# Tiles of 32 queries of four heads, with scores first in TensorE's slot and penalties and exponentials ahead of the other copies on ScalarE

### What is the reference?

```python
def reference(x, ctx_1024, g_xattn, g_ffn, Wq, Wk, Wv, W_proj, b_proj, kernel, input_scale, kernel_scale, bias):
    # x, ctx_1024: (32, 256, 512) f32; Wq, Wk, Wv: (16, 512, 64); W_proj: (1024, 512); kernel: (512, 512) bf16
    index, memory = _layernorm(x), ctx_1024
    q = jnp.einsum('bte,hed->bhtd', index, Wq)
    k = jnp.einsum('bse,hed->bhsd', memory, Wk)
    v = jnp.einsum('bse,hed->bhsd', memory, Wv)
    scores = jnp.einsum('bhtd,bhsd->bhts', q, k) * 64 ** (-0.5)
    scores = jnp.where(jnp.tril(jnp.ones((256, 256), bool)), scores, -inf)
    thresh = jax.lax.top_k(scores, 25)[0][..., -1:]
    att = jax.nn.softmax(jnp.where(scores >= thresh, scores, -inf), axis=-1)
    out = jnp.einsum('bhts,bhsd->bhtd', att, v).transpose(0, 2, 1, 3).reshape(32, 256, 1024)
    x = x + jnp.tanh(g_xattn[0]) * (out @ W_proj + b_proj)
    y = fp8_gemm(_layernorm(x).astype(bf16), kernel)      # values rounded to float8_e4m3, sums in f32
    return x + jnp.tanh(g_ffn[0]) * (y.astype(bf16) + bias)
```

### What was edited?

A tile now holds 32 queries of each of four heads, so that it takes two pairs of heads for eight tiles `j` = 0 to 7 of 32 to 256 columns. They are dealt to two units: tiles 7, 0, 3, 4 (576 columns) to the even one, tiles 6, 1, 5, 2 (576 columns) to the odd one. Each score product writes 32 partitions. The tile of 32 columns (`SHORT`) finds its 25th largest value as the eighth largest of the negated scores, which ScalarE copies to `short_neg`. q and k are projected two pairs ahead, and four of them are kept. V is applied, and heads are copied and split, for two pairs at once. TensorE begins a slot with the scores. ScalarE begins one with the copy of the scores and the penalties, then empties the q and k bank, and makes the exponentials ahead of the copies of heads, V and turned probabilities. The diff, cut to its core:

```diff
@@ -49,13 +48,22 @@
-S_AT = {3: 0, 0: 256, 1: 320, 2: 448}
-P_AT = {3: 0, 0: 256, 1: 384, 2: 512}
-BANK_AT = {3: 0, 0: 256, 1: 0, 2: 128}
-TILES = (3, 0, 1, 2)
-SIDE = {3: 0, 0: 0, 1: 1, 2: 1}
-S_LEN, P_LEN, BANK0 = 640, 768, 320
-WIDTH = {j: ROWS * (j + 1) for j in TILES}
+ROWS = 32
+HALVES = (((7, 0), (3, 4)), ((6, 1), (5, 2)))
+TILES = tuple(a + b for a, b in HALVES)
+WIDTH = {j: ROWS * (j + 1) for j in range(8)}
+SIDE = {7: 0, 0: 0, 3: 1, 4: 1, 6: 0, 1: 0, 5: 1, 2: 1}
+BANK_AT = {7: 0, 0: 256, 3: 0, 4: 128, 6: 0, 1: 256, 5: 0, 2: 256}
+HALF_LEN = ((288, 288), (320, 352))
+HALF_AT = ((0, 288), (576, 896))
+S_LEN, R_LEN, P_LEN = 1248, 576, 768
+S_AT = {j: HALF_AT[b][h] + BANK_AT[j] for b in range(2) for h in range(2) for j in HALVES[b][h]}
+P_AT = {j: 384 * h + BANK_AT[j] for b in range(2) for h in range(2) for j in HALVES[b][h]}
+R_AT = {7: 0, 3: 256, 4: 384, 6: 0, 1: 224, 5: 288, 2: 480}
+SHORT = 0
...
@@ -64,18 +72,19 @@
            ("qk", 1), ("v", 0, 1),
            ("qk", 2), ("tx", 0), ("tx", 1),
            ("qk", 3), ("v", 1, 0),
-           ("qk", 4), ("v", 1, 1),
-           ("qk", 5), ("tc", 0), ("tc", 1), ("ft",), ("qk", 6),
+           ("qk", 4), ("tc", 0), ("tc", 1),
+           ("qk", 5), ("v", 1, 1), ("ft",),
            ("fm", 0), ("fm", 1),
-           ("qk", 7)]
+           ("qk", 6), ("qk", 7)]
+V_SLOTS = {0: (0, 0), 1: (0, 1), 3: (1, 0), 5: (1, 1)}
 G_PER_IT = len(G_ORDER)
-G_BEFORE = 2 * TT + 1
+G_BEFORE = 2 * TT + 2
 PEELED = 2
 def half_of(h):
-    return slice(h * ROWS, (h + 1) * ROWS)
+    return slice(h * HD, (h + 1) * HD)
 def static(it):
...
@@ -358,7 +386,7 @@
             def project_qk(it, p):
-                nxt = (p + 1) % PAIRS
+                nxt = (p + 2) % PAIRS
                 bank = general(it, ("qk", p))
                 if static(it) and it == 0 and nxt % 2 == 0 and nxt > 0:
...
@@ -401,28 +429,34 @@
             def score(it, p):
                 u = PAIRS * it + p
-                if not has_unit(it, p + 1) or p == 0:
-                    pe.wait_ge(g_free, g_before(it) if p == 0 else g_count(it, ("qk", p - 1)))
+                b = p % 2
+                if b == 0:
+                    pe.wait_ge(g_free, g_before(it) if p == 0 else g_count(it, ("qk", 5 if p == 6 else p - 1)))
                 if has_unit(it, p - 1):
                     pe.wait_ge(scores_copied, 2 * u)
                 pe.sem_inc(pe_passed, 1)
                 for n in range(2):
                     for half in range(2):
-                        j = TILES[n] if half == 0 else TILES[3 - n]
+                        j = HALVES[b][half][n if (b, half) != (0, 1) else 1 - n]
                         at, w = BANK_AT[j], WIDTH[j]
-                        for h in range(2):
-                            mine, dst = half_of(h), half_of(h ^ SIDE[j])
-                            nc.tensor.matmul(ps_s[half][dst, at:at + w],
-                                             q_pair[mine, p % 2, j * ROWS:(j + 1) * ROWS], k_pair[mine, p % 2, 0:w],
+                        for h in range(4):
+                            mine, group, pair = half_of(h % 2), h ^ SIDE[j], (p - b + h // 2) % 4
+                            nc.tensor.matmul(ps_s[half][group * ROWS:(group + 1) * ROWS, at:at + w],
+                                             q_pair[mine, pair, j * ROWS:(j + 1) * ROWS], k_pair[mine, pair, 0:w],
                                              start=(n == 0), stop=False)
                 for half in range(2):
-                    pair = TILES[2 * half:2 * half + 2]
+                    pair = HALVES[b][half]
                     first, second = ((BANK_AT[j] + WIDTH[j]) // ROWS - 1 for j in pair)
                     blocks = ps_s[half][:].rearrange("p (b s) -> p b s", s=ROWS)
-                    for h in range(2):
-                        mine, dst = half_of(h), half_of(h ^ SIDE[pair[0]])
-                        last = nc.tensor.matmul(blocks[dst, first:second + 1:second - first, :], ident16[mine, mine],
-                                                causal[mine], start=False, stop=True)
+                    at, mask = slice(first, second + 1, second - first), causal[:, 0:2, :]
+                    gap = slice(first + 1, P // ROWS * 2) if b == 1 else None
+                    for h in range(4):
+                        mine, group = half_of(h % 2), h ^ SIDE[pair[0]]
+                        dst, one = blocks[group * ROWS:(group + 1) * ROWS], ident16[mine, h % 2 * HD:h % 2 * HD + ROWS]
+                        if gap:
+                            nc.tensor.matmul(dst[:, gap, :], one, causal[mine, 2:2 + gap.stop - gap.start, :],
+                                             start=False, stop=False)
+                        last = nc.tensor.matmul(dst[:, at, :], one, mask[mine], start=False, stop=True)
                     last.then_inc(scores_done, 1)
             def turn_prob(it, p, lag):
...
@@ -446,19 +481,21 @@
             def times_v(it, p, lag):
                 u = PAIRS * it + p - lag
-                pair = (p - lag) % PAIRS
-                pe.wait_ge(turned_copied, 2 * u + 2)
+                pe.wait_ge(turned_copied, 2 * u + 4)
                 if has_unit(it, p - lag - 1):
-                    pe.wait_ge(head_copied, u)
-                blocks = prob_t[:].rearrange("p (b t) -> p b t", t=ROWS)
-                for chunk, js, slot in ((0, (0, 1), 0), (0, (2, 3), 2), (1, (2, 3), 4)):
-                    for h in range(2):
-                        cols = slice((pair % 4) * P + h * HD, (pair % 4) * P + (h + 1) * HD)
-                        dst = ps_x[half_of(h), 256 + js[0] * ROWS:256 + (js[1] + 1) * ROWS]
-                        first, second = (2 * (slot + n) + (h ^ SIDE[j]) for n, j in enumerate(js))
-                        last = nc.tensor.matmul(dst, v_half[:, pair // 4, chunk, cols],
-                                                blocks[:, first:second + 1:second - first, :],
-                                                start=(slot < 4), stop=(slot != 2))
+                    pe.wait_ge(head_copied, quads(it, p - lag))
+                for n in range(2):
+                    pair = (p - lag + n) % PAIRS
+                    for chunk, group, t0 in ((0, 0, 0), (0, 1, P), (1, 2, P)):
+                        for h in range(2):
+                            cols = slice((pair % 4) * P + h * HD, (pair % 4) * P + (h + 1) * HD)
+                            c, j = 2 * n + h, 4 if group else 0
+                            one, two = c ^ SIDE[j], c ^ SIDE[j + 2]
+                            probs = bass.AP(prob_t[:].tensor, group * 4 * P + one * ROWS,
...
@@ -515,44 +552,42 @@
             pe.wait_ge(c_split, 1)
             pe.wait_ge(w_split, 2)
             project(ps_g[0], "k", ct_hi, ct_lo, 0, T).then_inc(g_full, 1)
+            pe.wait_ge(g_free, 2 * TT)
+            project(ps_g[1], "q", xt_hi, xt_lo, 1)
+            project(ps_g[1], "k", ct_hi, ct_lo, 1, T).then_inc(g_full, 1)
             def body(it, parity):
                 first_bank[0] = g_first(it, parity)
                 for p in range(PAIRS):
-                    if p < 6 and has_unit(it, p + 1):
-                        project_qk(it, p)
-                    if has_unit(it, p - 3):
-                        times_v(it, p, 3)
                     if has_unit(it, p):
                         score(it, p)
-                    if p == 7 and has_unit(it, p + 1):
+                    if p < 6 and has_unit(it, p + 2):
                         project_qk(it, p)
-                    if has_batch(it, 0):
-                        if p in (0, 1):
-                            project_v(it, 0, p)
-                        if p in (3, 4):
-                            project_v(it, 1, p - 3)
+                    if p == 7 and has_unit(it, 8):
+                        project_qk(it, 6)
+                    if has_unit(it, p - 5):
+                        project_out(it, p, 5)
+                    if p % 2 == 0 and has_unit(it, p - 4):
+                        times_v(it, p, 4)
+                    if p in V_SLOTS and has_batch(it, 0):
+                        project_v(it, *V_SLOTS[p])
                     if has_batch(it, 1):
                         if p == 2:
                             turn_x(it, 0)
                             turn_x(it, 1)
-                        if p == 5:
+                        if p == 4:
                             turn_c(it, 0)
                             turn_c(it, 1)
+                        if p == 7:
+                            project_qk(it, 7)
                     if has_batch(it, -2):
                         if p == 6:
                             ffn(it, 0)
                             ffn(it, 1)
-                    if p < 7 and has_unit(it, p - 2):
-                        turn_prob(it, p, 2)
-                    if has_unit(it, p - 4):
-                        project_out(it, p, 4)
-                    if p == 7 and has_unit(it, p - 2):
+                    if has_unit(it, p - 2):
```

(122 more changed lines are left out.)

109 lines of the change are left out of this document (58 added, 51 removed).

### Where does the old version spend its time?

How to read it: one execution, slowest core, us unless ns; L and a number is a source line. 1 busy time by engine, 2 the same in 40 slices (tenths; PEclk the granted TensorE clock), 3 DMA queues, 4 the chain that set the end, 5 groups by cost and what they waited for, 6 DMA issues and landing times.

```text
span 2448.9 us, 68366 instructions
## 1 busy us (share of the span) xinstructions
PE 2250.7 (92%) x19937; PEld 1924.0 (79%) x19968; DVE 2224.9 (91%) x11307; ACT 1724.5 (70%) x5302; POOL 1773.5 (72%) x2767
## 2 busy tenths in 40 slices
PE   6979999999999999999999999999999999999994
PEld 5768878788787888878788787887888888788882
DVE  6998999989999999999999999999999999999994
ACT  5756777776777776767777777776777777777773
POOL 4556777767777777777777777777777777677775
PEclk8999999999999999999999999999999999999996
DMA  4221222222222222222222222222222222222221
GB/s 146 99 100 54 95 89 89 78 97 79 97 88 88 79 96 80 96 80 96 79 90 86 97 79 97 79 88 89 96 80 87 87 89 87 92 84 89 77 79 69
DMA packets 80977, 215.71 MB, mean 88 GB/s; under 512 B 7088, under 2 KB 13872, under 8 KB 80560
## 3 DMA queue, kind: packets, MB, share of 16 engines
q10 hardware_dynamic: 35712, 130.04, 16.1%
q1 hardware_dynamic: 44848, 80.62, 9.8%
HBM read 189.66 MB, written 20.97 MB: 86 GB/s over the span
## 4 chain that ended last, share of the span: by engine, by line
PE 47%; DVE 27%; ACT 10%; issue 8%; POOL 7%; ACTq 1%; DMA 0%; DVEq 0%; POOLq 0%; another core or an unknown queue 0%; SPq 0%
PE ps_g L355 19%; DVE rest L794 12%; DVE top L789 11%; PE ps_g L380 9%; PE ps_y L480 6%; PE ps_x L459 4%; PE ps_s L415 4%; PE ps_t L436 2%; POOL prob L962 2%; DVE bn L803 1%; POOL prob L917 1%; ACT prob L602 1%; ACT prob L613 1%; ACT prob_t L621 1%; PE ps_g L388 1%
## 5 line engine op out<-in xcount | busy, mean ns | idle before, releaser
L789 DVE MAX8 top<-rest 128x8 f32<-128x256 f32 (+3 forms) x3072 | 759.2, 308 | 0.0
L917 POOL TENSOR_SCALAR prob<-prob,row_inv 128x256 f32<-128x256 f32 (+3 forms) x1024 | 412.3, 423 | 477.6 <-DVE row_inv L772 476.1
L794 DVE MATCH_REPLACE8 rest<-top,rest 128x256 f32<-128x256 f32 (+3 forms) x2048 | 609.5, 308 | 0.0
L613 ACT ACTIVATE prob<-prob,max_bias 128x256 f32<-128x256 f32 (+3 forms) x1024 | 428.3, 427 | 224.3 <-POOL prob L962 224.3
L962 POOL TENSOR_TENSOR prob<-scores,prob 128x320 f32<-128x320 f32 x512 | 438.6, 877 | 77.2 <-ACT prob L602 77.1
L566 ACT COPY qk_pair<-ps_g 128x512 f32<-128x512 f32 x256 | 150.3, 587 | 350.8 <-PE ps_g L355 348.5
L480 PE MATMUL ps_y<-w_out,head_hi 128*128 128x512 f32 x1024 | 381.9, 413 | 6.4 <-DVE res L871 4.5
L789 DVE MAX8 top<-scores 128x8 f32<-128x256 f32 (+3 forms) x1024 | 258.8, 312 | 130.9 <-ACT scores L590 127.8
L355 PE MATMUL ps_g<-xt_hi,wq_hi 128*128 128x256 f32 x1024 | 303.3, 296 | 74.2 <-ACT dense L685 34.1
L602 ACT ACTIVATE prob<-scores,thr_bias 128x256 f32<-128x256 f32 (+3 forms) x1024 | 356.9, 430 | 12.7 <-DVE thr_bias L798 12.5
L355 PE MATMUL ps_g<-ct_hi,wk_hi 128*128 128x256 f32 x1024 | 295.5, 289 | 19.8 <-POOL ct_lo L936 19.8
(11 more groups left out here) (106 smaller groups left out, 5747.5 us busy)
## 6 DMA issues: line engine op xcount, KB each, us to landing
w_out<-w_out_kept ACTq DMA_DIRECT2D x248, 512.0 KB, 3.3
x_in<-in_x SPq DMA_DIRECT2D x32, 512.0 KB, 4.1
x_in<-in_ctx SPq DMA_DIRECT2D x32, 512.0 KB, 4.6
res<-in_x SPq DMA_DIRECT2D x32, 512.0 KB, 3.3
out<-res SPq DMA_DIRECT2D x32, 512.0 KB, 2.9
w_out_kept<-w_out SPq DMA_DIRECT2D x8, 512.0 KB, 2.9
w_out_raw<-in_L_xattn_W_proj SPq DMA_DIRECT2D x8, 256.0 KB, 4.1
res<-in_L_xattn_Wq SPq DMA_DIRECT2D x3, 512.0 KB, 6.5
```

The lines of the kernel that those rows point to most:

```text
L613: nc.scalar.activation(at, at, ACT.Exp, bias=max_bias[:, b, j:j + 1], scale=SCALE, accum_out=row_sum[:, b, j:j + 1]).then_inc(exp_done, 1)
L789: found[j] = step(nc.vector.max(top[:, b, j, 8 * r:8 * r + 8], tile(scores, b, j) if r == 0 else tile(rest, None, j)))
L794: found[j] = step(nc.vector.match_replace(tile(rest, None, j), top[:, b, j, 8 * r:8 * r + 8], tile(scores, b, j) if r == 0 else tile(rest, ...
L917: return nc.gpsimd.tensor_scalar(out_, in_, a, b, ALU.mult, ALU.mult)
```

### How fast was the old version?

| | |
|---|---|
| median of three runs | 2448.58 us |
| profiled execution, its own time | 2450.76 us |
| its span | 2448.9 us |
| mean granted TensorE clock | 0.985 |
| VectorE waiting for copied scores | 127.8 us in 123 waits |
| ScalarE busy | 1724.5 us (70%) |
| GpSimd busy | 1773.5 us (72%) |
| chain that ended last | TensorE 47%, VectorE 27%, ScalarE 10%, issue 8%, GpSimd 7% |

### What did the forecast say?

TensorE was to bound the kernel: near 2,365 us busy, less about 50 us of closing modelled tails, plus some 40 us of start and short gaps, gives about 2,355 us, range 2,275 to 2,445 us.

### Faster or slower?

Slower: a run takes 9.1% more time than it did.

The changed kernel takes 2670.81 us (median of four runs, 2669.57 to 2672.71) beside 2449.37 us before: a ratio of 1.0908, 95% interval 1.0889 to 1.0927. It is slower by 221 us; the profiled execution spans 2670.0 us at a mean granted TensorE clock of 0.943 (0.985 before).

The account below looks back on a forecast made before the run.

Parts of the forecast that it names:

- some 40 us of start and short gaps: On TensorE: of about 198 us without work before, some 40 us of start and short gaps would stay.
- The sum: TensorE near 2,365 us busy, less about 50 us of modelled tails, plus some 40 us of gaps: about 2,355 us.
- modelled tails of matmuls: On TensorE: some busy time is modelled tails that close when it waits less, about 50 us.
- VectorE gets less work and no longer bounds: VectorE's search: 120 us saved by fewer columns, 140 us by dropped passes; it ends near 1,965 us.
- short cut of the 32-column tile: On VectorE, every second unit: the tile drops five of seven passes, about 1.1 us, or 140 us in all.
- VectorE's wait for scores: VectorE's 127.8 us wait for copied scores should mostly go, with scores first in the slot and copied first.
- TensorE gets 115 us more from narrow products: TensorE's score and penalty instructions, more and narrower, add 0.45 us a unit, or 115 us; busy near 2,365 us.
- The prediction's way to the other side: On TensorE: issue-bound, twelve penalty instructions keep 65 ns; 1.0 us more a unit, about 2,510 us; slower overall given 0.15.

### Why was the prediction wrong?

The forecast was 2355 us, faster; measured were 2670.81 us.

- **Main cause of the measured outcome.** The change moved the output product of a batch's last pair from the end of TensorE's slot 3 to slot 4, behind that slot's scores and projections, while VectorE still adds its result at the head of its own slot 4 (a slot is one of the eight steps, one per unit, that every engine walks in an iteration). Before, VectorE came for it 3.2 us after its end; now it stands idle 5.45 us, and its thresholds come so late that GpSimd, ScalarE and, 4.58 us an iteration, TensorE wait in turn (157.8 us in all). With that product alone put first in slot 4 the kernel took 2507.6 us; with the addition alone moved to slot 5 it took 2502.9 us. So 163 to 168 of the 221 us hang on this one distance. The new slot order has a part in it: slot 4 no longer begins with q and k but with the scores that VectorE's pace follows, and with the product first VectorE still waits 1.56 us an iteration. That these 1.56 us are due to the slot order is read from the rows; no run put q and k back ahead of the scores.
- **The step that failed: that TensorE would keep only some 40 us of start and short gaps.** The sum took TensorE's work and assumed that its idle time, 198 us before, would shrink once VectorE was relieved. It never laid the diff's new lags (output product five units behind, no longer four) and slot order against the place where VectorE reads `ps_y`. The idle time went to 318 us. With the product first in its slot it is 198 us and with the later addition 209 us, so the 40 us fail without the stall too. Of the 198 us there, 51.2 are gaps ahead of score products for which the trace shows no releaser, 46.2 waits for heads copied by ScalarE and 33.2 waits for heads split by GpSimd. Another term of the sum, 50 us for modelled tails of matmuls that would close, is shown by no run.
- **The lower clock.** The prediction had no term for it. Behind the stall of one iteration TensorE works at a granted clock of 0.80, 0.50 and 0.85 in three stretches of 2 us, behind the next one at 0.50, 0.50 and 0.72. With 18 useless products put into each wait the clock stayed at 1.00 there and the kernel was 55 us faster (2615.66 us), so about 55 us were paid for the clock. With the product first in its slot, and no useless products, all stretches from 1000 to 1090 us are at 1.00. So these 55 us are probably part of the 163 to 168 us; the mean clock of that kernel, 0.965, is still below the 0.985 of the kernel before. The Trainium skill, "TensorE: Matmul & The Clock Gate", section "HAM oscillation — how this bites in real kernels", describes a like case, a wait (there for DMA) in every round after which the array starts at the lower clock; this case's trace agrees, with 0.50 in stretches of 2 us behind the wait.
- **VectorE gets less work and no longer bounds: right, with its saving too large.** Its busy time fell by 215 us to 2009.4 (forecast: by 260 to about 1965). The term that was off most is the short cut of the 32-column tile, forecast at 140 us: with it undone, in the kernel with the product first, VectorE had 80 us more busy time and the kernel took 31 us longer. VectorE's wait for scores was forecast to go and grew, from 127.8 to 346.8 us; it is 336.5 us in the kernel with the later addition too, which is 168 us faster, so that this wait is not the loss.
- **TensorE gets 115 us more from narrow products: right in direction, too large.** Its busy time grew by 101 us, but only by 58 and 43 us in the two kernels without the stall (2308.3 and 2293.6 us), since work at the lower clock takes longer (an output product 0.63 us at 1073.76, behind the wait, against 0.40 at 1061.00). The rows of the changed kernel:

```profile
1107.30 0.72 PE L444 MATMUL ps_s<-qk_pair 64*32 64x224 f32 x32
1107.82 0.18 PE L457 MATMUL ps_s<-causal,ident 64*32 64x32 bf16 x1
...
1108.16 0.39 PE L383 MATMUL ps_g<-xt_hi,wq_hi 128*128 128x256 f32 x1
...
1116.00 0.72 PE L444 MATMUL ps_s<-qk_pair 64*32 64x256 f32 x32
1116.51 0.37 PE L459 MATMUL ps_s<-causal,ident 64*32 64x64 bf16 x8
1116.82 0.39 PE L383 MATMUL ps_g<-xt_hi,wq_hi 128*128 128x256 f32 x1
```

Scores and mask take 0.86 us in the odd unit (1107.30 to 1108.16) and 0.82 in the even one (1116.00 to 1116.82), against 0.76 before; 0.08 us a unit is about 21 us, where 0.45 us a unit were forecast. The 32 score products start within 0.52 us, as the 16 did within 0.50. The prediction's way to the other side, an end at about 2510 us because twelve mask products a unit keep their 65 ns each, did not happen: the 8 of the even unit take 0.31 us and the 16 of the odd one 0.34 us, or 39 and 21 ns each. The time beyond 2510 us had another reason. The Trainium skill, "TensorEngine Tiling (Array Packing)", section "Key Properties", says that different tiles can load weights and multiply in parallel; the trace agrees, with twice the products in 0.52 us.

- **ScalarE's new order was no cause.** With the heads copied ahead of the exponentials as before, the kernel took 2684.7 us.
- **What stays open.** Both kernels without the stall (the product first, or the addition later) are still 51 to 55 us above the kernel before. Of that, about 21 us are the wider scores and mask, worked out from the rows above. The rest (a longer start, a granted clock of 0.965 to 0.967 in place of 0.985, a stop at the loop's end) was not taken apart by a run. Why the relieved VectorE brings no gain even then is only argued from the busy times: TensorE was as busy as VectorE before, 92% against 91%, and neither its work nor its 198 us of idle time shrank.

### What carries over to other kernels?

When a change shifts the lag of a stage, go through every reader of what that stage writes and count the slots between the two before adding up any engine's work: a result that comes 5 us late once per iteration can outweigh 215 us taken from the busiest engine but one. Repair the distance between writer and reader, not the last link of the chain: with the head split put ahead of the row division, the kernel took 2595.4 us, and the stall came a slot later, as a wait for weights. Do not drop an engine's idle time from the sum only because another engine is relieved: TensorE's 198 us were still there once the stall was gone. And price a stall of TensorE with the slow stretch behind it, here about two fifths on top (1.8 us beside 4.58).

### What did the runs show of the hardware?

Thirty-two score products of 64 rows by 32 columns start within 0.52 us, 16 ns each, where sixteen of 64 by 64 took 0.50 us. Eighteen useless products in each wait of 4.58 us made the kernel faster by 55 us; its mean granted clock rose from 0.943 to 0.971.
